# A graph network of two layers on one core: the eviction of a slot's products, moved behind the weighing of the next batch in layer 0

## The chip, the cores and the metric

One core of one Trainium2 chip. The metric is device time in microseconds (us) of one execution. Engines are named as in the profile: PE (TensorE matmuls; PEld are its weight loads), DVE (VectorE), ACT (ScalarE), POOL (GpSimd), SP (SyncE). A "q" behind an engine's name stands for its sequencer, which handles registers, waits and DMA issues.

## The reference

Two layers of a relational graph convolution on 12,500 nodes of 128 features and 200,000 edges, sorted by destination, each with one of 8 relations; then a layer norm.

```python
def _rgcn_conv(x, src, dst, et, basis, comp, root, bias):
    W = jnp.einsum('rb,bio->rio', comp, basis)
    xw = jnp.einsum('ni,rio->nro', x, W)
    msgs = xw[src, et]
    seg = dst * N_REL + et
    summed = jax.ops.segment_sum(msgs, seg, num_segments=N_NODES * N_REL)
    cnt = jax.ops.segment_sum(jnp.ones((msgs.shape[0],), x.dtype), seg, num_segments=N_NODES * N_REL)
    mean = summed / jnp.maximum(cnt, 1.0)[:, None]
    agg = mean.reshape(N_NODES, N_REL, HIDDEN).sum(axis=1)
    return agg + x @ root + bias
...
for l in range(N_LAYERS):
    h_new = jax.nn.relu(_rgcn_conv(h, src, dst, edge_type, basis[l], comp[l], root[l], bias[l]))
    h = h_new + h
...
x = _layernorm(x + h, axis=-1)
```

## The kernel before

Per layer, a table `products` in DRAM holds x times W of every node and relation (1024 numbers a node). The 200,000 edges are 1563 tiles of 128. POOL gathers each tile's 128 rows from the table into one of 100 places of `ring` (L384, an indirect DMA of 128 x 512 bytes). The nodes are 98 windows of 128; a step joins one tile with one window that it reaches, and 8 steps are a batch: 208 batches a layer, 104 pairs.

A batch passes through three engines. ACT weighs (`weigh_batch`, L610): it scales the tile in the ring by one over its edge's count and writes it to `rows`, 8 activations of 128x128. DVE builds one-hot matrices (`four_steps`, L1000, four steps at a time). PE multiplies `rows` with `onehot` (`scatter`, L794) into four banks, two per batch. DVE adds each step's 128x128 to the window's columns of `aggT` (`add_step`, L1010). `rows`, `onehot` and the banks hold two batches.

Within layer 0 the windows that are complete are turned into layer 1's table on the way. A slot is one window's turn: DVE makes the new features (`new_nodes`, L1028 and L1029: hnew and hT) once the batch before has been added; PE multiplies hnew with layer 1's weights, two products of 128x512 into banks 4 and 5 (L809), and with the root weights into bank 6 (L813); ACT copies the two products to a buffer (`keep_slots`, L624), evicts the root product with the bias to `aggT` (L627), and issues the store of 512 KB to layer 1's table (L630). Three buffers (the halves of `S`, and `third`) take turns: ahead of a slot's copies ACT waits until the store three slots back has landed and tells POOL of it (L621). In the sparse batches 0 to 191 each odd batch has one slot, in batches 192 to 207 each has two (`DENSE`), and the rest follow behind the last batch (`last_slots`). Which window a slot works on, and which columns and ring places a step uses, comes from tables in DRAM that each engine loads into registers (L600 on ACT for the 8 steps of a batch, L280 for a slot's column, L1014 on DVE).

All engines run their queues in order. The order on ACT before is: weigh batch b, and when b is odd, its slot, then weigh batch b + 1. On PE it is scatter of b, then the slot's products; on DVE it is one-hots of b with the adds of b - 1 between, then `new_nodes`. The loop bodies hold six batches (`UNROLL`); the first six batches stand ahead of the loop.

What ties the engines: ACT weighs step k of batch b once the tile has landed (semaphore `landed`) and PE has scattered that half of batch b - 2 (`scattered`). PE scatters once the rows are weighed, the one-hots made and batch b - 2 added. PE's products of a slot wait for hnew and for the copies of the slot before (`staged`, `agg_ready`). POOL gathers in groups of five, ten in flight; SP lets a group through (`pass_on`, L494 and L496) when the gathers ten back have landed and when ACT has weighed every step of the tiles that had the places before. The ring runs up to 90 tiles ahead of the weighing.

Of the kernel before, what the change touches and what calls it, by code (L numbers as in the profile page):

```python
# [16 lines left out]
def build(nc, x, srcT, src_tail, etT, et_tail, dst_ends, dst, et, basis, comp, root, bias, out):  # L17
# [11 lines left out]
    BATCHES = -(-(TILES + WINDOWS - 1) // BATCH)  # L29
# [22 lines left out]
    UNROLL = 6  # L52
    SLOT_BUFS = 3
    SPARSE = 192
    DENSE = 2
    assert SPARSE % UNROLL == 0 and UNROLL // 2 == SLOT_BUFS and SPARSE < BATCHES
    slot_batch = [b for b in range(1, SPARSE, 2)] + [b for b in range(SPARSE, BATCHES) for _ in range(DENSE)]
# [29 lines left out]
    with ExitStack() as ctx:  # L87
# [144 lines left out]
        layers = [Layer(n) for n in range(LAYERS)]  # L232
# [20 lines left out]
        def over_batches(eng, body, slots_of=None):  # L253

            for b in range(UNROLL):
                body(b, b, b >= 2)
                if slots_of and b % 2:
                    slots_of(b, b // 2, 1)
            turns = (SPARSE if slots_of else BATCHES) // UNROLL
            with eng.Fori(1, turns) as i:  # L260
                for u in range(UNROLL):
                    body(i * UNROLL + u, u, True)
                    if slots_of and u % 2:
                        slots_of(i * UNROLL + u, i * SLOT_BUFS + u // 2, 1, (u // 2, i))
            for b in range(turns * UNROLL, BATCHES):
                body(b, b % UNROLL, True)
                if slots_of:
                    slots_of(b, slot_batch.index(b), DENSE)

        def last_slots(slots_of):  # L270

            for j in range(IN_LOOP, SLOTS, BATCH):
                slots_of(BATCHES, j, min(BATCH, SLOTS - j))

        def buffer_of(j, known):

            return known or (j % SLOT_BUFS, j // SLOT_BUFS)

        def slot_columns(engine, j, n):
            _, cols = nc.values_load_multi_w_load_instructions(  # L280
                slot_col[bass.ds(j, n), :].rearrange("s a -> a s"), engines=[engine],
                min_val=0, max_val=(DUMMY + SLOT_BUFS - 1) * WIN, skip_runtime_bounds_check_because=TRUE_BY_SCHEDULE)
            return cols
# [246 lines left out]
        def _(act):  # L530
# [67 lines left out]
            def weigh_batch(L, b, u, late):  # L598

                _, v = nc.values_load_multi_w_load_instructions(  # L600
                    step_tile[bass.ds(b * BATCH, BATCH), :].rearrange("(a s) c -> a (s c)", a=1),
                    engines=[mybir.EngineType.Activation], min_val=0, max_val=(RING - 1) * P,
                    skip_runtime_bounds_check_because=TRUE_BY_SCHEDULE)
                for k in range(BATCH):
                    if k % 4 == 0:
                        act.wait_ge(L.landed, v[2 * (k + 3)] & COUNT_BITS)
                        act.nop(nofuse=True)
                        if late:
                            act.wait_ge(L.scattered, 2 * (b - 2) + k // 4 + 1)
                    s.activation(rows[0:R, u % 2 * BATCH + k, :], ring[0:R, bass.ds(v[2 * k + 1], P)], ACT.Copy,  # L610
                                 scale=relnorm[0:R, 1, bass.ds(b * BATCH + k, 1)]).then_inc(L.weighted, 1)

            def keep_slots(b, first, n, known=None):

                L = layers[1]
                cols = slot_columns(mybir.EngineType.Activation, first, n)
                for k in range(n):
                    j, (q, turn) = first + k, buffer_of(first + k, known)
                    if known or j >= SLOT_BUFS:
                        act.wait_ge(L.stored[q], turn * 16)  # L620
                        act.sem_inc(slot_landed, 1)  # L621
                    for half in range(2):
                        act.wait_ge(L.multiplied, j * 2 + half + 1)
                        s.activation(slot_stage[q][:, half * 512:(half + 1) * 512], bank[4 + half][:], ACT.Copy  # L624
                                     ).then_inc(L.staged, 1)
                    act.wait_ge(L.root_made, j + 1)
                    s.activation(aggT[:, bass.ds(cols[k], WIN)], bank[6][:, 0:WIN], ACT.Identity,  # L627
                                 bias=biasT[:, L.n:L.n + 1]).then_inc(L.agg_ready, 1)
                    act.wait_ge(L.staged, j * 2 + 2)
                    act.dma_start(products[1].rearrange("(n r) f -> n (r f)", r=RELS)[bass.ds(cols[k], WIN), :],  # L630
                                  slot_stage[q]).then_inc(L.stored[q], 16)

            act.wait_ge(tables_out, 48)
            act.wait_ge(slots_out, 16)
            over_batches(act, lambda b, u, late: weigh_batch(layers[0], b, u, late), keep_slots)
            last_slots(keep_slots)
            for j in range(SLOTS, SLOTS + SLOT_BUFS):
                act.wait_ge(layers[1].stored[j % SLOT_BUFS], 16 * (j // SLOT_BUFS))
# [450 lines left out]
```

## Time and profile before

| | us |
|---|---|
| runs: median of 3 | 6050.07 (6038.43 to 6347.18) |
| profiled execution | 6042.2 |
| its span, first to last instruction | 6040.4 |
| PE, PEld busy | 2313.3, 1774.8 |
| DVE busy | 1764.1 |
| ACT busy | 1556.2 |
| POOL busy | 3025.8 |

Busy time counts engine instructions alone; register work, waits and DMA issues of the sequencers stand outside it. No engine's share says what sets the end: the rows below look at single stretches.

### The profile page before, as it was taken

What the parts mean: (1) busy time and instruction counts of PE and PEld (TensorE: products, weight loads), DVE (VectorE), ACT (ScalarE), POOL (GpSimd) and SP (SyncE); (2) the same over time, 40 slices, a digit from 0 to 9 for tenths busy, and PEclk for the clock granted to TensorE, in tenths of its full rate; (3) what the DMA queues carried; (4) which work ended last, traced back from release to release, by engine and by line L of the source; (5) the groups of instructions that cost most, each with busy time, mean ns of one, the idle gap of its engine ahead of it and who ended that gap; (6) DMA issues with size and microseconds to landing.
All of it is one profiled execution on the core that took longest, in us unless ns stands there. A gap on an engine that the chain in (4) does not pass through costs nothing. (4 is left out here: it accounts for less than half of the span.)

```text
span 6040.4 us, 57825 instructions
## 1 busy us (share of the span) xinstructions
PE 2313.3 (38%) x9183; PEld 1774.8 (29%) x9183; DVE 1764.1 (29%) x5048; ACT 1556.2 (26%) x4450; POOL 3025.8 (50%) x3197
## 2 busy tenths in 40 slices
PE   7733223332332333233326574333333333333336
PEld 4322222222222222222224232322333332323326
DVE  7302222222222222222223112232333323332326
ACT  5522222222222222222224242222222222222224
POOL 0445544554454455444451415666666666666662
PEclk9866666666666666666667686555555555555557
DMA  7611111111111111111112342111111111111112
GB/s 239 221 35 53 52 51 54 53 53 53 53 53 53 55 54 53 55 50 52 52 53 89 106 183 82 43 42 43 42 43 45 43 44 42 44 44 44 43 43 86
DMA packets 196120, 392.32 MB, mean 65 GB/s; under 512 B 66394, under 2 KB 106378, under 8 KB 196050
## 3 DMA queue, kind: packets, MB, share of 16 engines
q0 software_dynamic: 101584, 209.20, 13.6%
q10 hardware_dynamic: 55060, 118.79, 5.1%
q1 hardware_dynamic: 39406, 63.57, 3.1%
q8 instruction: 22, 0.36, 0.0%
q14 instruction: 48, 0.39, 0.0%
HBM read 225.40 MB, written 165.93 MB: 65 GB/s over the span
## 5 line engine op out<-in xcount | busy, mean ns | idle before, releaser
L384 POOL DMA_INDIRECT ring<-products,idx x3000 | 2837.7, 946 | 2597.9 <-SPq L496 1507.8
L794 PE MATMUL bank<-onehot,rows 128*128 128x128 f32 x6656 | 1536.1, 412 | 3394.3 <-ACT rows L610 1828.5
L794 PEld LDWEIGHTS bank<-onehot,rows 128*128 128x128 f32 x6656 | 1363.4, 307 | 3562.8 <-issue 2215.1
L610 ACT ACTIVATE rows<-ring,relnorm 128x128 f32 x3328 | 1034.0, 388 | 2438.7 <-remote 1077.6
L1010 DVE TENSOR_TENSOR aggT<-aggT,bank 128x128 f32 x3328 | 953.1, 286 | 2268.5 <-issue 1230.8
L1000 DVE TENSOR_TENSOR onehot<-bank,relnorm 128x512 f32<-128x512 f32 x832 | 572.9, 689 | 1313.2 <-issue 1268.0
L809 PE MATMUL bank<-W,hnew 128*128 128x512 f32 x808 | 427.3, 651 | 144.5 <-issue 88.1
L624 ACT ACTIVATE S<-bank 128x512 f32<-128x512 f32 x270 | 153.8, 596 | 1159.6 <-remote 1073.8
L809 PEld LDWEIGHTS bank<-W,hnew 128*128 128x128 f32 x808 | 148.6, 207 | 280.5 <-issue 239.4
L624 ACT ACTIVATE third<-bank 128x512 f32<-128x512 f32 x134 | 76.0, 596 | 592.3 <-remote 539.2
L1028 DVE SCALAR_TENSOR_TENSOR hnew<-aggT,hT 128x128 f32 x202 | 59.0, 292 | 444.1 <-issue 302.4
L704 PE MATMUL bank<-W,hT 128*128 128x512 f32 x392 | 173.9, 599 | 7.8 <-ACT ring L565 6.9
L384 POOL DMA_INDIRECT ring<-products,idx_rest x126 | 119.2, 946 | 100.8 <-SPq L496 65.2
L565 ACT ACTIVATE ring<-bank 128x512 f32<-128x512 f32 x196 | 115.9, 597 | 62.5 <-PE bank L704 46.4
L813 PEld LDWEIGHTS bank<-hnew,rootW 128*128 128x128 f32 x404 | 77.8, 195 | 130.7 <-issue 123.6
L704 PEld LDWEIGHTS bank<-W,hT 128*128 128x128 f32 x392 | 73.4, 192 | 94.7 <-issue 87.8
L691 PE MATMUL bank<-onehot,relnorm 128*128 128x128 f32 x256 | 51.1, 354 | 108.4 <-issue 86.4
L813 PE MATMUL bank<-hnew,rootW 128*128 128x128 f32 x404 | 81.0, 283 | 23.6 <-issue 19.7
L627 ACT ACTIVATE aggT<-bank,biasT 128x128 f32 x202 | 74.3, 368 | 40.9 <-remote 40.9
L691 PEld LDWEIGHTS bank<-onehot,relnorm 128*128 128x128 f32 x256 | 43.5, 239 | 116.0 <-issue 99.4
L544 ACT ACTIVATE relnorm<-ident,rows 128x128 f32<-128x128 f32 x128 | 43.2, 397 | 130.7 <-remote 81.7
L430 POOL TENSOR_SCALAR aggT<-aggT 128x512 f32<-128x512 f32 x12 | 19.7, 1639 | 93.6 <-DVE aggT L1010 93.6
(150 smaller groups left out, 635.3 us busy)
## 6 DMA issues: line engine op xcount, KB each, us to landing
products<-S ACTq DMA_DIRECT2D x135, 512.0 KB
products<-ring SPq DMA_DIRECT2D x97, 512.0 KB
ring<-products,idx POOLq DMA_INDIRECT x3000
products<-third ACTq DMA_DIRECT2D x67, 512.0 KB
S<-x ACTq DMA_DIRECT2D x24, 256.0 KB, 4.5
onehot<-x ACTq DMA_DIRECT2D x24, 256.0 KB, 3.4
out<-S SPq DMA_DIRECT2D x24, 256.0 KB, 3.2
ring<-products,idx_rest POOLq DMA_INDIRECT x126
```

The costliest lines, as they stand in the source:

```text
L384: g.indirect_dma_start(out=ring[0:R, slot * P:(slot + 1) * P], out_offset=None, in_=products[L.n], in_offset=bass.IndirectOffsetOnAxis(ap= ...
L565: s.activation(stage[0:n, i % STAGES, half * 512:(half + 1) * 512], bank[T_BANKS[j % len(T_BANKS)]][0:n, :], ACT.Copy).then_inc(L.staged, 1)
L610: s.activation(rows[0:R, u % 2 * BATCH + k, :], ring[0:R, bass.ds(v[2 * k + 1], P)], ACT.Copy, scale=relnorm[0:R, 1, bass.ds(b * BATCH + k ...
L624: s.activation(slot_stage[q][:, half * 512:(half + 1) * 512], bank[4 + half][:], ACT.Copy).then_inc(L.staged, 1)
L627: s.activation(aggT[:, bass.ds(cols[k], WIN)], bank[6][:, 0:WIN], ACT.Identity, bias=biasT[:, L.n:L.n + 1]).then_inc(L.agg_ready, 1)
L691: t.matmul(bank[4 + q % 2][:, r % 4 * H:(r % 4 + 1) * H], diag[:, n % 8], basis_sb[:, l, b, :], start=(b == 0), stop=(b == BASES - 1)).the ...
L704: t.matmul(bank[banks[j % len(banks)]][0:w.stop - w.start, :], hT[:, w], W[:, L.n, half * 512:(half + 1) * 512], start=True, stop=True).th ...
L794: last = t.matmul(bank[2 * (u % PB) + k // 4][:, k % 4 * P:(k % 4 + 1) * P], rows[0:R, at, :], onehot[0:R, at, :], start=True, stop=True)
L809: t.matmul(bank[4 + half][:], hnew[:, q], W[:, 1, half * 512:(half + 1) * 512], start=True, stop=True).then_inc(L.multiplied, 1)
L813: t.matmul(bank[6][:, 0:WIN], rootW[:, 1, :], hnew[:, q], start=True, stop=True).then_inc(L.root_made, 1)
L1000: v.tensor_tensor(onehot[0:R, at:at + 4, :], seg_psum[0:R].unsqueeze(1).to_broadcast([R, 4, P]), keys, ALU.is_equal).then_inc(L.onehots, 1)
L1010: v.tensor_tensor(to, to, bank[2 * (u % PB) + k // 4][:, k % 4 * P:(k % 4 + 1) * P], ALU.add).then_inc(L.added, 1)
```

## The change

On ACT, the eviction of a slot (`keep_slots`) moves behind the weighing of the batch that follows, in all of layer 0. The odd batch's slot is then evicted behind the next even batch; a batch of two slots has both evicted behind the next batch's weighing, and the last batch's two directly behind it. Twelve batches, not six, stand ahead of the loop. The other engines' programs are the same.

```diff
             act.wait_ge(tables_out, 48)
             act.wait_ge(slots_out, 16)
-            over_batches(act, lambda b, u, late: weigh_batch(layers[0], b, u, late), keep_slots)
+            L = layers[0]
+
+            for b in range(2 * UNROLL):
+                weigh_batch(L, b, b, b >= 2)
+                if b and b % 2 == 0:
+                    keep_slots(b - 1, b // 2 - 1, 1)
+            with act.Fori(2, SPARSE // UNROLL) as i:
+                for u in range(UNROLL):
+                    weigh_batch(L, i * UNROLL + u, u, True)
+                    if u == 0:
+                        keep_slots(i * UNROLL - 1, i * SLOT_BUFS - 1, 1, (SLOT_BUFS - 1, i - 1))
+                    elif u % 2 == 0:
+                        keep_slots(i * UNROLL + u - 1, i * SLOT_BUFS + u // 2 - 1, 1, (u // 2 - 1, i))
+            for b in range(SPARSE, BATCHES):
+                weigh_batch(L, b, b, True)
+                keep_slots(b - 1, slot_batch.index(b - 1), slot_batch.count(b - 1))
+            keep_slots(BATCHES - 1, slot_batch.index(BATCHES - 1), DENSE)
             last_slots(keep_slots)
```

## Rows read from the trace of the kernel before

**Rows 1.** busy us (x instructions) per stage: PE, PEld, DVE, ACT, POOL; clock, DMA

```profile
1000.00:1500.00 500.00, 159.67 (x676) 128.70 (x675) 133.51 (x387) 108.41 (x331) 251.24 (x266) 0.65 0.18 53
...
4000.00:5000.00 1000.00, 351.15 (x1392) 303.01 (x1392) 303.28 (x874) 221.26 (x700) 619.27 (x655) 0.54 0.17 43
```

**Rows 2.** who waited for whom, 1000 to 3000 us: total us, times, longest

```profile
ACT S L624 <- remote: 730.5, 47, 16.9
POOL ring L384 <- SPq L496: 700.6, 72, 12.2
```

**Rows 3.** line L610, 1000 to 3000 us: xcount, ns min/median/max, first, last

```profile
L610 ACT ACTIVATE rows<-ring,relnorm x1112: 384/386/403, 1001.3 to 2985.7; 128x128 f32 x186
```

**Rows 4.** timeline of POOL: start us, duration us, ... [idle before <-what ended it]

```profile
1514.35 0.95 POOL L384 DMA_INDIRECT ring<-products,idx  x1 [9.92 <-SPq L496]
...
1531.85 0.94 POOL L384 DMA_INDIRECT ring<-products,idx  x1 [0.30 <-issue]
1543.05 0.95 POOL L384 DMA_INDIRECT ring<-products,idx  x1 [10.25 <-SPq L496]
```

**Rows 5.** timeline of ACT in the same pair of batches

```profile
1512.72 2.44 ACT L610 ACTIVATE rows<-ring,relnorm 128x128 f32 x8 [4.03 <-issue]
1517.47 2.44 ACT L610 ACTIVATE rows<-ring,relnorm 128x128 f32 x8 [2.31 <-issue]
1535.72 1.09 ACT L624 ACTIVATE third<-bank 128x512 f32<-128x512 f32 x2 [15.81 <-remote]
...
1536.96 0.34 ACTq L630 DMA_DIRECT2D products<-third  x1
1541.52 2.44 ACT L610 ACTIVATE rows<-ring,relnorm 128x128 f32 x8 [4.46 <-issue]
```

**Rows 6.** timeline of PE, same pair: the products of the slot

```profile
1522.82 2.37 PE L809 MATMUL bank<-W,hnew 128*128 128x512 f32 x4 [0.17 <-DVE hT L1029]
...
1525.03 0.38 PE L813 MATMUL bank<-hnew,rootW 128*128 128x128 f32 x2
```

**Rows 7.** timeline of DVE, same pair and the next

```profile
1518.39 1.54 DVE L1010 TENSOR_TENSOR aggT<-aggT,bank 128x128 f32 x4
1522.20 0.29 DVE L1028 SCALAR_TENSOR_TENSOR hnew<-aggT,hT 128x128 f32 x1 [2.26 <-issue]
...
1529.98 0.69 DVE L1000 TENSOR_TENSOR onehot<-bank,relnorm 128x512 f32<-128x512 f32 x1 [7.29 <-issue]
...
1545.12 1.55 DVE L1010 TENSOR_TENSOR aggT<-aggT,bank 128x128 f32 x4 [3.50 <-PE bank L794]
```

**Rows 8.** lines L280 and L600, 1500 to 1600 us: register work, ns min/median/max

```profile
L280 ACTq ALU_OP  x5: 15/712/713, 1521.5 to 1579.8; - x5
...
L280 DVEq ALU_OP  x3: 66/66/66, 1521.2 to 1577.8; - x3
...
L600 ACTq TENSOR_LOAD <-step_tile x7: 1920/1945/2187, 1510.4 to 1595.6; - x7
```

**Rows 9.** timeline of ACT in layer 1

```profile
4513.71 0.40 ACT L610 ACTIVATE rows<-ring,relnorm 128x128 f32 x1 [1.01 <-issue]
...
4524.38 1.28 ACT L610 ACTIVATE rows<-ring,relnorm 128x128 f32 x4 [8.84 <-remote]
...
4547.09 1.28 ACT L610 ACTIVATE rows<-ring,relnorm 128x128 f32 x4 [12.37 <-remote]
```

**Rows 10.** timeline of the first stretch of gathers: POOL, PE, ACT

```profile
421.37 0.95 POOL L384 DMA_INDIRECT ring<-products,idx  x1 [52.69 <-SPq L496]
...
426.64 1.98 PE L809 MATMUL bank<-W,hnew 128*128 128x512 f32 x4 [0.71 <-issue]
...
440.68 0.60 ACT L624 ACTIVATE S<-bank 128x512 f32<-128x512 f32 x1 [16.38 <-remote]
```

**Rows 11.** ACT lines, batches of two slots: busy us, mean ns | idle <-releasers

```profile
L624 ACT ACTIVATE S<-bank 128x512 f32<-128x512 f32 x36 | 21.5, 597 | 41.7 <-PE bank L809 40.2 <-issue 0.4
L624 ACT ACTIVATE third<-bank 128x512 f32<-128x512 f32 x20 | 11.9, 597 | 26.9 <-PE bank L809 26.3
```

## The prediction

> **What bounds the kernel now.** I first cut the span into stages. Layer 0's batches 0 to 191, 96 pairs with one slot each, hold nearly half of the time, and in them no engine is full: of 500 us POOL works 251, ACT 108, DVE 134, PE 160 [rows 1]. In layer 1, which weighs and scatters the same batches with no slots between them, POOL issues 655 gathers in 1000 us; in layer 0 it issues 266 in 500 [rows 1]. So a gather costs 1.53 us there and 1.88 us here. Something beside the gathers costs a fifth, and the list of waits names two candidates: POOL waits for SP's line L496 700.6 us in 2000, in 72 stops of 9.7 us, and ACT waits 15.5 us at a time ahead of the slot copies [rows 2]. SP passes groups of five gathers on only when ACT has weighed the tiles that held their ring places, so POOL's stop is ACT's lateness.
>
> The unit is a pair of batches with one slot. ACT weighed 1112 steps in the 2000 us, 69.5 pairs, 28.8 us each [rows 3]; the layer's 1563 gathers over 104 pairs are 15 a pair. The timelines then give the anatomy of one pair. I call the even batch A, the odd one B (its slot is made behind it), the next two A' and B'. POOL issues 15 gathers in a row, 1.25 us apart, from 1514.35 to 1532.79, and stands until 1543.05 [rows 4]: 18.4 + 10.3 us. ACT weighs A and B at 1512.72 and 1517.47, is through with B at 1519.91, and copies the slot's first product only at 1535.72; it issues the store until 1537.30, and weighs A' at 1541.52 [rows 5]. POOL starts 1.53 us after that. The stop of POOL is therefore a serial chain: 2.93 us from POOL's last gather to ACT's copy, 1.58 us of copies and store issue, 4.22 us of loading the next batch's values, 1.53 us until weights pass SP: 10.26 us.
>
> Why the copy starts so late decides the case. PE was through with both products at 1525.19 and with the root product at 1525.41 [rows 6]: ten microseconds before ACT went on. In the same time DVE, which had made hnew at 1522.20, took 7.29 us to reach its next onehot [rows 7], and an address addition on ACT took 712 ns where one on DVE ahead of that stretch took 66 [rows 8]. So while POOL issues gathers back to back, from some microseconds into the stretch on, the queues of ACT and DVE step at about 0.7 us an instruction and PE's completions aren't seen; all of it comes free 2.9 us after the last gather. I call that the release. Layer 1 has it too: ACT steps at 1.4 us a weighing at 4513.71 and resumes 4 at a time at 4524.38 and 4547.09, after 8.84 and 12.37 us of waiting [rows 9]. The eviction isn't short of work from PE; it sits on the wrong side of a release.
>
> **The change part by part.** It removes and adds no work: in each pair two copies, the bias eviction, a store issue and the loads are there as before. Moved behind the weighing of A' are the load of the slot's column, the wait for the store three slots back with its increment, two waits for products, one for the root, and the store on ACT's queue. The prologue of twelve batches instead of six lengthens the program, not its path; I cost it at nothing, and at most at one load of values a batch, 4 us x 6, if those came late.
>
> The order becomes A', evict B, B', A'', evict B'. Behind ACT's wait for B's products now stands B' instead of A', and POOL waits for that through SP. A' itself waits for the scatter of A, whose second half DVE could already add at 1518.39, 4.0 us into the stretch [rows 7], so nothing holds A' but stepping. PE's next product needs the staged copies of the slot before, and DVE's next hnew the root eviction two slots back; both sit ahead of B' on ACT, which PE and DVE wait for anyway, so I take them as covered (uncovered: the 1.58 us of the copies a pair).
>
> What it is worth hangs on whether B's products are seen before the stretch closes over them. Two ends:
>
> If they are not seen (held), ACT finishes A' and stands at the eviction until the release. Then come 1.58 + 4.22 + 1.53 us again, only B' is weighed in place of A': nothing gained, 0 us a pair.
>
> If they are seen, the eviction runs inside the stretch. From B's end, 5.6 us into it [rows 4, 5], the code has about 23 sequencer steps to the next weighing's first activation: 4 for the slot's column, 12 for waits, copies and the store, 7 for the values. At 0.71 us each [rows 8] that is 16.3 us, 21.9 us into the stretch, 0.5 us after the release (18.44 + 2.93 = 21.37). At 1.4 us [rows 9] half of it is left and the load of 4.22 us falls behind the release. POOL's stop would be 2.93 + 0.5 + 1.53 = 5.0 us or 2.93 + 4.22 + 1.53 = 8.7 us: 5.3 or 1.6 us gained; between them 3.4.
>
> Here a page bears on the load. Loads of the batch's values took 1.95 us for 16 registers, 122 ns each [rows 8]. The Trainium skill (Runtime: NRT & Kernel Launch, Instruction fetch mechanics) states about 200 ns a register even in bulk, 3.2 us for these, an estimate by which a load that moves into the stretch would be worth 1.25 us more a pair; the row decides, and the terms here go by it.
>
> When are products seen? At 4.0 us the scatter's end was; in the very first stretch, begun at 421.37, the slot's products ran from 426.64 to 428.62, 5.3 to 7.3 us in, and ACT copied the first at 440.68, 19.3 us in [rows 10]. The limit lies between 4.0 and about 6.3 us (half of those products' time). In the loop now the second product ends 10.8 us in [rows 4, 6]. With the change, A' has been weighed before the release, so DVE need not stand 3.50 us for its scatter as it does at 1545.12 [rows 7], and B' is the first weighing behind the release, 4.8 us sooner than now [rows 5]. The products of B' then end 3.5 to 4.8 us earlier, the first and the second between 5 and 7 us into the stretch: on the limit. And when they are seen, POOL restarts sooner, so that the next ones fall later in their stretch. I expect the pairs to alternate, half held and half not: (0 + 3.4) / 2 = 1.7 us a pair, 96 pairs, **163 us**, with ends 0 and 3.4 x 96 = 326 us.
>
> Batches 192 to 207, two slots each, run after most gathers: there the waits are plain. ACT stands 40.2 + 26.3 us for PE's slot products in 14 batches [rows 11], 4.75 us a batch. The change puts the next batch's weighing there. PE's two slots alone take 2 x 2.6 us [rows 6] ahead of its next scatter, so I count half of the wait as gone: 2.5 us x 16 = **40 us** (ends 0 and 4.75 x 16 = 76). Late slots at the layer's end and layer 1 keep their order: 0.
>
> The sum: 6042.2 us of the profiled execution (6040.4 of span and 1.8 around it; the median of the runs, 6050.1, lies 0.1% over it) minus 163 minus 40 is 5839: **5840 us**, 3.4% less.
>
> **The rivals.** Held (0.28): every pair's products miss the limit, and the eviction is a release later as now. For it: the first stretch of before, where hnew came early and the product still waited 19.3 us [rows 10]. Against it: 3.5 to 5 us of shift against a limit of 4.0 to 6.3. Only the 40 us stay: **6000 us**. The rule of the Trainium skill (Perfetto Trace Analysis, Identifying the Most-Contended Engine) to optimise the engine of highest occupancy first speaks for this outcome, as ACT isn't that engine; against it the trace shows POOL standing 9.7 us a pair for ACT [rows 2].
>
> As in layer 1 (0.12): every eviction falls inside the stretch, and the release finds ACT at a weighing. For it: layer 1 stops POOL far less, 1.53 us a gather, 22.9 us a pair [rows 1]. Against: DVE and ACT have the slots' work on top. The gain is at most 28.8 - 22.9 = 5.9 us a pair, 566 us, plus 40: 5440; with three quarters of it, **5580 us**.
>
> Two stops in a pair (0.12, slower): ACT stands at the eviction of B with only A' weighed behind the last release; then 7.5 gathers run out, POOL stops, the release frees the eviction, B' follows, POOL stops again. A pair then costs 18.4 + 4.5 (a stop as in layer 1, 22.9 - 18.4) + 10.3 = 33.2 us, 4.4 more. It decides once more than half of the pairs do it (held in one stretch, weighing at the release in the next); with all, +422 us, with half of them, +211 - 40: **6210 us**. Against it: ACT goes on to A'' without a wait when held, which refills the stretch to 15 gathers.
>
> The forecast has 0.48.
>
> **How the numbers follow.** The range reaches from both stops gaining 3.4 us a pair with 50 us (5666) to held with nothing in the late batches (6040): **5660 to 6045**, which leaves out most of the layer-1 case and the slower one. A measurement of this kernel tells about 2%, 121 us, from no change. Faster by more needs 0.85 us a pair beside the 40: most of the forecast (0.45) and all of the layer-1 case, **0.57**; within 2%: held and the rest, **0.31**; slower **0.12**.
>
> **What would show it.** In the timeline of ACT the slot's copies stand behind two weighings, in about half of the pairs less than 21 us into a stretch and the rest at the release. POOL's stop falls from 9.7 us to about 8 in the mean, still some 15 gathers a stretch. The wait of ACT ahead of L624 falls in 192 to 207. DVE's add behind the release no longer waits for PE. I am wrong if the copies all stay at the release (held), if stretches of 5 or 10 gathers become common (two stops), or if the stepping begins at another point of the stretch than now.

## The result: the time falls to 0.93 of before, twice the gain forecast

The changed kernel takes 5604.2 us in the median (5592.0 to 5624.3, 8 runs) beside 6039.4 us before: a ratio of **0.9285** (95% 0.9268 to 0.9302), 435 us less between the medians. The forecast was 5840 us, its range 5660 to 6045. The profiled execution of after took 5584.1 us, its span 5582.3.

In the changed file the lines behind the edit stand 16 lower: the slot's products are L825, the scatter L810, the DVE adds L1026. ACT's L610, L624, L627 and POOL's L384 keep their numbers.

Where the time went is read from ACT's first weighing of each stage (us; the last three columns are experiments told below):

| stage | before | after | before, gathers 1.55 us apart | after, 1.55 us apart | after, 1.47 us apart |
|---|---|---|---|---|---|
| start to batch 0 | 419.0 | 422.5 | 290.9 | 290.4 | 296.8 |
| batches 0 to 192 | 2758.4 | 2336.5 | 2249.8 | 2249.1 | 2129.9 |
| 192 to 207 | 192.0 | 153.2 | 190.9 | 174.1 | 166.7 |
| 207 to layer 1 | 285.6 | 288.8 | 172.6 | 175.6 | 175.1 |
| layer 1, 0 to 207 | 2307.5 | 2305.7 | 2313.2 | 2312.2 | 2199.4 |

So 422 us came out of the pairs (4.4 us each) and 39 out of the batches of two slots.

The stretches of [rows 1], in after (busy us and instructions of PE, PEld, DVE, ACT, POOL; clock, DMA share, GB/s): POOL issues 308 gathers where it issued 266, in layer 1 655 as before.

```profile
1000.00:1500.00 500.00, 202.12 (x768) 151.49 (x768) 149.32 (x442) 132.48 (x388) 290.85 (x308) 0.63 0.22 62
4000.00:5000.00 1000.00, 353.50 (x1392) 304.80 (x1392) 301.45 (x868) 217.50 (x692) 617.87 (x655) 0.53 0.17 43
```

ACT's weighings of after between 1000 and 2700 us, beside [rows 3]: the same 1112 steps, 69.5 pairs, in 1682 us in place of 1984, 24.2 us a pair.

```profile
L610 ACT ACTIVATE rows<-ring,relnorm x1112: 384/386/403, 1001.4 to 2683.3; 128x128 f32 x186
```

The waits of after in the same 1700 us (us, times, longest), beside [rows 2]: POOL stood 35% of the stretch and now stands 23%; ACT's wait for the slot's products in S, put down to what the trace calls remote, was 37% and is 3%.

```profile
POOL ring L384 <- SPq L496: 391.0, 72, 9.4
...
ACT S L624 <- remote: 59.3, 12, 8.3
```

The anatomy of a pair, POOL and then ACT in after, beside [rows 4, 5]. The stretch begun at 1517.50 finds A' weighed at 1520.36; the slot of B is copied at 1523.70, 6.2 us into the stretch, where before it was copied 21.4 us in; values are loaded inside the stretch, and at 1536.83, 0.6 us behind POOL's last gather, ACT weighs. POOL's stop is 4.25 us. The next pair shows the other face: copies at 7.2 and 12.1 us into the stretch and the root eviction at 17.8, each late, none held to the release.

```profile
1517.50 0.94 POOL L384 DMA_INDIRECT ring<-products,idx  x1 [4.86 <-SPq L496]
...
1535.26 0.94 POOL L384 DMA_INDIRECT ring<-products,idx  x1 [0.30 <-issue]
1540.45 0.94 POOL L384 DMA_INDIRECT ring<-products,idx  x1 [4.25 <-SPq L496]
```

```profile
1520.36 2.44 ACT L610 ACTIVATE rows<-ring,relnorm 128x128 f32 x8 [2.91 <-issue]
1523.70 1.08 ACT L624 ACTIVATE third<-bank 128x512 f32<-128x512 f32 x2 [0.90 <-issue]
...
1536.83 0.40 ACT L610 ACTIVATE rows<-ring,relnorm 128x128 f32 x1 [11.74 <-issue]
...
1547.70 0.60 ACT L624 ACTIVATE S<-bank 128x512 f32<-128x512 f32 x1 [1.97 <-PE bank L825]
1552.59 0.60 ACT L624 ACTIVATE S<-bank 128x512 f32<-128x512 f32 x1 [4.29 <-remote]
1558.29 0.37 ACT L627 ACTIVATE aggT<-bank,biasT 128x128 f32 x1 [5.10 <-remote]
```

PE's products of these two slots, beside [rows 6], end 6.5 and 7.9 us into their stretch, in place of 10.8.

```profile
1521.98 1.98 PE L825 MATMUL bank<-W,hnew 128*128 128x512 f32 x4 [1.80 <-DVE hT L1045]
...
1546.40 1.98 PE L825 MATMUL bank<-W,hnew 128*128 128x512 f32 x4 [1.98 <-DVE hT L1045]
```

DVE's adds behind the release, which waited 3.50 us for PE [rows 7], wait no more:

```profile
1540.15 1.54 DVE L1026 TENSOR_TENSOR aggT<-aggT,bank 128x128 f32 x4
```

Over all stretches of 15 gathers from 560 us to batch 192 (82 in after, 89 before), medians: products end at 7.5 us (before 10.0), first copy 8.7 (21.4), second 10.1 (21.9), root eviction 12.9 (22.4), POOL's stop 5.6 (10.3). No eviction of after had its first copy at the release.

ACT between the weighings of 192 and 206, beside [rows 11] (busy us, mean ns, idle before): 68.6 us of idle time ahead of the copies became 40.3.

```profile
L624 ACT ACTIVATE S<-bank 128x512 f32<-128x512 f32 x36 | 20.3, 587 | 30.7 <-PE bank L825 15.6 <-remote 15.1
L624 ACT ACTIVATE third<-bank 128x512 f32<-128x512 f32 x18 | 10.2, 588 | 9.6 <-PE bank L825 7.3 <-issue 2.3
```

### The profile page after: what moved, and what is told of

It is laid out like the page before. It is cut to its first block and busy times, and to the rows that moved or that the text cites. A ratio compares the mean times of both kernels' runs of the same rounds, so it can differ in the third digit from the quotient of the medians.

```text
span 5582.3 us, 57773 instructions
## 1 busy us (share of the span) xinstructions
PE 2357.0 (42%) x9183; PEld 1754.6 (31%) x9183; DVE 1748.1 (31%) x5048; ACT 1573.2 (28%) x4450; POOL 3019.5 (54%) x3197
## 5 line engine op out<-in xcount | busy, mean ns | idle before, releaser
L384 POOL DMA_INDIRECT ring<-products,idx x3000 | 2831.5, 944 | 2161.8 <-SPq L496 1095.3
L810 PE MATMUL bank<-onehot,rows 128*128 128x128 f32 x6656 | 1489.9, 399 | 2758.1 <-DVE onehot L1016 1425.3
L810 PEld LDWEIGHTS bank<-onehot,rows 128*128 128x128 f32 x6656 | 1313.1, 295 | 2925.6 <-DVE onehot L1016 1954.5
L610 ACT ACTIVATE rows<-ring,relnorm 128x128 f32 x3328 | 1036.5, 388 | 2885.0 <-remote 1390.1
L1026 DVE TENSOR_TENSOR aggT<-aggT,bank 128x128 f32 x3328 | 951.5, 286 | 1773.8 <-issue 1205.6
L825 PE MATMUL bank<-W,hnew 128*128 128x512 f32 x808 | 517.5, 772 | 275.1 <-issue 118.0
L825 PEld LDWEIGHTS bank<-W,hnew 128*128 128x128 f32 x808 | 168.9, 233 | 441.7 <-issue 385.0
L624 ACT ACTIVATE S<-bank 128x512 f32<-128x512 f32 x270 | 158.8, 595 | 455.5 <-remote 177.3
L384 POOL DMA_INDIRECT ring<-products,idx_rest x126 | 119.0, 944 | 88.6 <-SPq L496 52.7
L829 PEld LDWEIGHTS bank<-hnew,rootW 128*128 128x128 f32 x404 | 94.5, 237 | 165.9 <-issue 157.1
L627 ACT ACTIVATE aggT<-bank,biasT 128x128 f32 x202 | 73.6, 365 | 219.5 <-remote 151.0
L624 ACT ACTIVATE third<-bank 128x512 f32<-128x512 f32 x134 | 78.7, 595 | 194.7 <-issue 126.4
L829 PE MATMUL bank<-hnew,rootW 128*128 128x128 f32 x404 | 92.8, 317 | 25.8 <-issue 21.0
```

The costliest lines, as they stand in the source:

```text
L384: g.indirect_dma_start(out=ring[0:R, slot * P:(slot + 1) * P], out_offset=None, in_=products[L.n], in_offset=bass.IndirectOffsetOnAxis(ap= ...
L810: last = t.matmul(bank[2 * (u % PB) + k // 4][:, k % 4 * P:(k % 4 + 1) * P], rows[0:R, at, :], onehot[0:R, at, :], start=True, stop=True)
L825: t.matmul(bank[4 + half][:], hnew[:, q], W[:, 1, half * 512:(half + 1) * 512], start=True, stop=True).then_inc(L.multiplied, 1)
L829: t.matmul(bank[6][:, 0:WIN], rootW[:, 1, :], hnew[:, q], start=True, stop=True).then_inc(L.root_made, 1)
L1026: v.tensor_tensor(to, to, bank[2 * (u % PB) + k // 4][:, k % 4 * P:(k % 4 + 1) * P], ALU.add).then_inc(L.added, 1)
```

## The experiments

The diffs are shortened to the lines that matter: the batches ahead of the loops and some calls are left out, and what `over_batches` or a constant stands for is written out.

### Where the gain comes from: each part alone

e1_sparse, diff to after:

```diff
             for b in range(SPARSE, BATCHES):
                 weigh_batch(L, b, b, True)
-                keep_slots(b - 1, slot_batch.index(b - 1), slot_batch.count(b - 1))
-            keep_slots(BATCHES - 1, slot_batch.index(BATCHES - 1), DENSE)
+                if b == SPARSE:
+                    keep_slots(b - 1, slot_batch.index(b - 1), 1)
+                keep_slots(b, slot_batch.index(b), DENSE)
```

> The change in batches 0 to 191 alone; batches 192 to 207 evict both slots behind their own weighing, as before. The traces of before and after put 422 us of the 435 gained between the first weighing and that of batch 192 (2758.4 us before, 2336.5 after) and 39 us between the weighings of 192 and 207 (192.0 and 153.2). Theory (two independent gains): 6039 - 422 = 5617 to 5645 us, and 192 us again between the weighings of 192 and 207. Rival (the sparse batches gain only because the late ones free something, or the twelve batches ahead of the loop bring it): the split comes out otherwise, under 300 us gained here.

Measured: 5653.8 us, ratio 0.9363 (0.9348 to 0.9379); 204.6 us from 192 to 207.

e2_dense, diff to before:

```diff
             for b in range(SPARSE, BATCHES):
                 weigh_batch(L, b, b, True)
-                keep_slots(b, slot_batch.index(b), DENSE)
+                if b > SPARSE:
+                    keep_slots(b - 1, slot_batch.index(b - 1), DENSE)
+            keep_slots(BATCHES - 1, slot_batch.index(BATCHES - 1), DENSE)
```

> The change in batches 192 to 207 alone; the loop over batches 0 to 191 and the six batches ahead of it are as before. Theory (two independent gains): 39 us gained, 6000 us, the weighings of 192 to 207 span some 153 us. Rival (the late gain needs the early one): no change, 6040 us.

Measured: 5996.1 us, ratio 0.9916 (0.9893 to 0.9940), less than 2% but clear of 1; 143.5 us from 192 to 207, 48.5 less than before. The two gains, 6.4% and 0.8%, add up to 7.2%, beside 7.15% for the whole change.

### What the stop consists of, and what holds the eviction

e3_values, diff to before, calls the eviction inside `weigh_batch`, behind the load:

```diff
+                    if between and k == 0:
+                        between()
                     if k % 4 == 0:
                         act.wait_ge(L.landed, v[2 * (k + 3)] & COUNT_BITS)
```

> The order of after, but the eviction stands between the load of the next batch's values and its weighing: load of A', eviction of B, weighing of A'. So the load of 4.2 us has left the chain behind the release, and nothing is weighed ahead of the eviction. Theory (products that end by some 10 us into a stretch of gathers are seen inside it, later ones only at the release): B is the second weighing behind the release as before, its products end 10 us into the stretch, the copies stay at 21.4 us; POOL's stop falls by the load alone, from 10.3 to about 6.2 us, 4.0 x 96 = 385 us: 5650 us. Rival (the load is not what the stop consists of; it only fills time until something else frees ACT): 6000 to 6040 us. Rival (a weighing must stand ahead of the eviction): 6040 us.

Measured: 5688.4 us, ratio 0.9418 (0.9402 to 0.9433). The copies stay at 21.5 us, products at 10.2 us, POOL's stop is 6.9 us. ACT, then POOL: the weighing follows the eviction at once, and POOL 1.5 us after it begins.

```profile
1510.69 1.08 ACT L626 ACTIVATE S<-bank 128x512 f32<-128x512 f32 x2 [16.08 <-remote]
...
1512.63 2.44 ACT L612 ACTIVATE rows<-ring,relnorm 128x128 f32 x8 [0.60 <-issue]
```

```profile
1514.16 0.94 POOL L384 DMA_INDIRECT ring<-products,idx  x1 [6.49 <-SPq L496]
```

So the stop is the serial chain that the prediction read, and the load is a third of it, with the eviction still held. This order, in which no copy is made inside a stretch, already gives 3.3 of the change's 4.4 us a pair (2439.9 us from batch 0 to 192).

e4_late, diff to after on PE (the prologue and the late batches accordingly):

```diff
                 for u in range(UNROLL):
                     scatter(L, i * UNROLL + u, u)
-                    if u % 2:
-                        multiply_slots(i * UNROLL + u, i * SLOT_BUFS + u // 2, 1, (u // 2, i))
+                    if u == 0:
+                        multiply_slots(i * UNROLL - 1, i * SLOT_BUFS - 1, 1, (SLOT_BUFS - 1, i - 1))
+                    elif u % 2 == 0:
+                        multiply_slots(i * UNROLL + u - 1, i * SLOT_BUFS + u // 2 - 1, 1, (u // 2 - 1, i))
```

> ACT as in after; on PE the products of the slot of B are made behind the scatter of A' in place of ahead of it (batches 0 to 191), so they end later in the stretch, by one scatter of some 2.5 to 4 us: about 11 us in, where after has them at 7.5 us in the median and before at 10.0. Theory (products must end by some 10 us into the stretch to be seen in it): most evictions are held until the release again, with the store and the load of the values behind it; POOL's stop is near 10 us and the time 5950 to 6010 us. Rival (distance: one weighing more between the weighing of B and its eviction is enough, whenever the products come): 5600 to 5640 us. Rival (the slot's chain through DVE and PE sets the pair): over 6040 us.

Measured: 5964.7 us, ratio 0.9874 (0.9858 to 0.9891): held again (2720.8 us from batch 0 to 192, 0.4 us a pair gained), though one weighing stands ahead of the eviction. PE, then ACT, in the stretch begun at 1535.83: both products end 7.7 us in, the copy comes 21.4 us in.

```profile
1541.63 1.88 PE L825 MATMUL bank<-W,hnew 128*128 128x512 f32 x4
```

```profile
1538.07 2.45 ACT L610 ACTIVATE rows<-ring,relnorm 128x128 f32 x8 [2.20 <-issue]
1557.25 1.08 ACT L624 ACTIVATE S<-bank 128x512 f32<-128x512 f32 x2 [16.73 <-remote]
```

Distance alone is worth nothing, then. But the products end 7.7 to 10.5 us in here (80% of the stretches) and are held, and 5.3 to 9.6 us in after and are seen: the time in the stretch alone doesn't decide either.

e8_halves, diff to after inside `scatter`:

```diff
                 for k in range(BATCH):
+                    if between and k == 4:
+                        between()
```

> ACT as in after; on PE the products of the slot of B stand between the two halves of the scatter of A' (batches 0 to 191). In the run with late products (behind the whole scatter) they ended 9.2 us into the stretch (7.7 to 10.5) and every eviction was held until 21.4 us; in after they end at 7.5 us (5.3 to 9.6, single ones at 10.7 to 11.2) and none was held. The two bands overlap, so the time alone doesn't part them; what differs is that PE has the scatter of A' to do behind the products in after, and nothing in the run with late products and in before. Theory (a product's completion reaches ACT inside a stretch when PE goes on working behind it, and at the release when PE then stands still): the products end at about 8.5 us, are seen, POOL's stop is 5 to 6.5 us: 5600 to 5680 us. Rival (the time in the stretch decides, with a limit near 8 us): most are held, 5850 to 5970 us.

Measured: 5805.5 us, ratio 0.9605 (0.9564 to 0.9646), between the two. Products end at 9.2 us, first copies spread from 7.9 to 21.4 us, and in 22 of 87 stretches the second copy stands 5.0 us behind the first, the time of four gathers. ACT in the stretch begun at 1245.20:

```profile
1252.80 0.60 ACT L624 ACTIVATE S<-bank 128x512 f32<-128x512 f32 x1 [3.31 <-issue]
1256.00 0.60 ACT L624 ACTIVATE S<-bank 128x512 f32<-128x512 f32 x1 [2.61 <-remote]
1261.02 0.37 ACT L627 ACTIVATE aggT<-bank,biasT 128x128 f32 x1 [4.42 <-remote]
```

e10_work, diff to before, behind the root product:

```diff
+                    if n == 1:
+                        for m in range(8):
+                            last = t.matmul(bank[0][:], ident[:], W[:, 1, 0:512], start=(m == 0), stop=(m == 7))
+                        last.then_inc(spun, 1)
+                        pe.wait_ge(spun, j + 1)
```

> The kernel before, with ACT's order of before; behind the root product of each slot of batches 0 to 191 PE does eight more 128x512 products of constants into a bank that is free until the next scatter, about 7 us of work, and waits for them. They compute nothing that is used. Theory (completions are seen when PE goes on working behind them): the products still end 10 us into the stretch, but ACT copies them at 10 to 17 us in place of 21.4, and POOL's stop falls from 10.3 to between 5 and 8 us: 5600 to 5850 us, with nothing but useless work added. Rival (the time in the stretch decides): copies at 21.4 us, 6040 us. Rival (more work on PE only delays the scatter): over 6040 us.

Measured: 6053.3 us, ratio 0.9997 (0.9979 to 1.0015). My theory fell: PE works on until 17.3 us into the stretch begun at 1519.50, and the copy comes at 21.45 us. PE, then ACT:

```profile
1529.77 7.03 PE L819 MATMUL bank<-W,ident 128*128 128x512 f32 x16
```

```profile
1540.95 1.09 ACT L625 ACTIVATE third<-bank 128x512 f32<-128x512 f32 x2 [15.88 <-remote]
```

e11_hnew, diff to before, for the slots of batches 0 to 191 (batches of two slots keep the old lines). The eviction waits for DVE's new nodes in place of PE's products, and copies a constant tile; the slots' results are left out:

```diff
-                        act.wait_ge(L.multiplied, j * 2 + half + 1)
+                        act.wait_ge(h_made, j + 1)
...
-                                     bank[4 + half][:], ACT.Copy
+                                     W[:, 1, half * 512:(half + 1) * 512], ACT.Copy
...
-                    act.wait_ge(L.root_made, j + 1)
+                    act.wait_ge(h_made, j + 1)
```

> The kernel before, with ACT's order of before. In batches 0 to 191 the eviction no longer waits for PE's products and copies a constant tile in their place (the result is not the reference's); it waits for DVE's new nodes alone, which stand 7.9 us into the stretch of gathers where the products end at 10.0. PE still makes the products. Theory (the completion is held back on its way from PE; ACT itself could go on): ACT copies at 8 to 14 us into the stretch, at the slow pace of its queue, POOL's stop falls from 10.3 to 5 to 7 us: 5600 to 5750 us. Rival (whatever a waiting ACT waits for, it is not woken before the release): the copies stay at 21.4 us, 6040 us.

Measured: 5654.0 us, ratio 0.9322 (0.9288 to 0.9356), and 2368.6 us from batch 0 to 192: 390 of the change's 422 us. With before's order and no wait for PE, ACT copies 14.2 us into a stretch in the median (80% between 9.4 and 17.7). In the one begun at 1504.04 it copies 10.1 us in, and what follows runs on at its slow pace:

```profile
1507.44 2.44 ACT L610 ACTIVATE rows<-ring,relnorm 128x128 f32 x8 [2.58 <-issue]
1514.15 1.15 ACT L624 ACTIVATE third<-W 128x512 f32<-128x512 f32 x2 [4.27 <-issue]
```

DVE's completion isn't held: in the median of 87 stretches the copy begins 0.03 us behind the new nodes, however late they come. In the stretch begun at 1453.91 that is 16.3 us in. DVE, then ACT:

```profile
1469.91 0.28 DVE L1030 SCALAR_TENSOR_TENSOR hT<-aggT,hT  x1
1470.23 1.15 ACT L624 ACTIVATE S<-W 128x512 f32<-128x512 f32 x2 [10.60 <-issue]
```

So neither ACT nor its waits are stopped; what is held is PE's completion on its way to it.

### What is left to gain by the order

e5_two, diff to after in the loop (prologue accordingly):

```diff
-                    if u == 0:
+                    if u == 1:
                         keep_slots(i * UNROLL - 1, i * SLOT_BUFS - 1, 1, (SLOT_BUFS - 1, i - 1))
-                    elif u % 2 == 0:
-                        keep_slots(i * UNROLL + u - 1, i * SLOT_BUFS + u // 2 - 1, 1, (u // 2 - 1, i))
+                    elif u % 2:
+                        keep_slots(i * UNROLL + u - 2, i * SLOT_BUFS + u // 2 - 1, 1, (u // 2 - 1, i))
```

> In batches 0 to 191 the slot of B is evicted two weighings later, behind the weighing of B', so its products are a stretch old when ACT comes to them; batches 192 to 207 as in after. Theory (what is left of POOL's stop in after, 5.6 us, is the eviction and load that run late in the stretch at the slow pace, first weighing 3.7 us behind the last gather): ACT evicts early in the stretch at full pace, has the values loaded at the release and weighs 2.9 us behind the last gather or earlier; the stop falls to 4.5 us as in layer 1, 1.0 x 96: 5500 to 5520 us. Rival (the eviction lies inside the stretch already, its place there is worth nothing): 5600 us. Rival (PE makes the next product only behind the copies, DVE the next nodes behind the root eviction, and both are now late): over 5650 us.

Measured: 5580.4 us, ratio 0.9226 (0.9203 to 0.9249). POOL's stop is 5.25 us in the median where I expected 4.5; the place inside the stretch is worth 12 us in batches 0 to 192.

e12_pair, diff to e5_two:

```diff
-                _, v = nc.values_load_multi_w_load_instructions(
-                    step_tile[bass.ds(b * BATCH, BATCH), :].rearrange("(a s) c -> a (s c)", a=1),
+                if u % 2 == 0:
+                    _, pair[0] = nc.values_load_multi_w_load_instructions(
+                        step_tile[bass.ds(b * BATCH, 2 * BATCH), :].rearrange("(a s) c -> a (s c)", a=1),
...
+                v = pair[0][u % 2 * 2 * BATCH:(u % 2 + 1) * 2 * BATCH]
```

> The version with the eviction two weighings later, and the values of a pair of batches in one load of 32 registers in place of two loads of 16, in both layers. Theory (what is left of POOL's stop is ACT's sequencer work at the slow pace inside the stretch): some seven steps of 0.7 us fewer a pair, of which a third ends up on the path: 1.5 us x 200 pairs in the two layers, 5280 us. Rival (the load lies beside waiting time and costs nothing): 5580 us. Rival (the one load of 32 registers, about 4 us, now stands wholly behind the release): over 5650 us.

Measured: 5597.2 us, ratio 0.9227 (0.9198 to 0.9257). Nothing changes in layer 0 (2323.9 us from batch 0 to 192, 2324.4 in e5_two), and layer 1 loses 33 us (2348.0 beside 2315.2). Fewer steps save no time here, though the gathers also break up otherwise: 49 of 100 stretches hold 15 of them, in e5_two 83 of 90.

### The distance of the gathers

All of these add to `gather` a memset of the tile `pad`, which has as many columns as the label says; n counts the gathers before this one:

```diff
+                pool.wait_ge(padded, n)
+                pool.nop(nofuse=True)
+                g.memset(pad[:], 0.0).then_inc(padded, 1)
                 g.indirect_dma_start(out=ring[0:R, slot * P:(slot + 1) * P], out_offset=None, in_=products[L.n],
```

> After, with one small memset (128x32) and a wait for the one before it on POOL ahead of each gather of both layers: the gathers come further apart, by an estimated 0.2 to 0.4 us where they are 1.25 us apart now. Theory (the queues of ACT, DVE and SP step slowly because the gathers follow each other without a pause): with the pause the slow steps become rare, ACT weighs through the stretch, the ring fills less often to a stop, and a pair costs 15 x 1.55 = 23.3 us and little more: 5500 to 5650 us. Rival (each gather slows the others for as long as it runs, whatever its distance): the pause is added, 0.3 x 3126 = 940 us at most, less what the stops give back: 5900 to 6500 us.

> After, with a memset of 128x384 on POOL ahead of each gather in both layers, where the memset of 128x32 (0.14 us) vanished in the 0.3 us between gathers and left their distance at 1.25 us. Here the distance should grow to about 1.5 us, an estimate from the memset of 0.14 us with 12 times the columns. Theory (the other queues step slowly because gathers follow each other without a pause): slow steps become rare, the stops of POOL shrink to under 2 us, 15 x 1.5 = 22.5 us and little more a pair: 5450 to 5600 us. Rival (each gather slows the others however far apart): 15 x 0.25 us more a pair in both layers, 200 x 3.75 = 750 us, less what the stops give back: 5900 to 6350 us.

> After, with a memset of 128x256 ahead of each gather. With 128x384 (0.43 us) the gathers came 1.55 us apart, no step of ACT, DVE or SP in the gathers of layer 0 took over 400 ns, POOL stopped for less than 2 us at a time, and the run took 5273 us with POOL the bound. From 0.14 us for 32 columns and 0.43 for 384 the memset here takes about 0.33 us and the distance is 1.44 us. Theory (the others are held up only when gathers come faster than about 1.42 us: 15 of them drain in 18.4 + 2.9 us): still no slow steps, and 0.11 us less a gather, some 3000 gathers: 4950 to 5050 us. Rival (the threshold lies above 1.44 us): slow steps and stops are back, 5450 to 5600 us.

> After, with a memset of 128x128 ahead of each gather: memset about 0.22 us, distance about 1.33 us, under the 1.42 us at which 15 gathers and their drain of 2.9 us would balance. Theory (a backlog that grows by the difference): the slow steps begin later in a stretch than now and the stops are shorter but there: 5200 to 5500 us. Rival (any pause is enough; 128x32 failed since it left the distance at 1.25 us): no slow steps, 4800 to 5000 us.

> After, with a memset of 128x320 ahead of each gather: about 0.38 us of memset and a distance of 1.50 us, between 1.44 us (5344 us, slow steps from about 10 us into a stretch) and 1.55 us (5273 us, no slow step, POOL the bound). Theory (a threshold between 1.44 and 1.55 us, above which only POOL's own pace counts): either no slow steps and 0.05 x 3000 = 150 us less than 5273, 5120 us, or slow steps here and there and 5250 to 5320 us; the second if the threshold lies above 1.50 us. Rival (what the slow steps cost grows slowly with the pace, without a threshold): 5300 us.

> After, with a memset of 128x288 ahead of each gather: distance about 1.47 us, between 1.44 us (5344 us, 504 of 7821 of ACT's register and wait instructions take over 400 ns) and 1.50 us (5118 us, 1 of 7972). Theory (a sharp threshold just above 1.44 us): no slow steps and 0.027 x 3000 = 80 us less than 5118: 5040 us. Rival (the threshold lies at 1.48 to 1.50 us): slow steps and stops return, 5150 to 5300 us.

Measured, all with the order of after. The last column counts the register and wait instructions of ACT's queue that took over 400 ns, of all such while gathers run:

| columns | memset us | distance us | time us | ratio (95%) | over 400 ns on ACT |
|---|---|---|---|---|---|
| none | - | 1.25 | 5604 | 0.9285 (0.9268 to 0.9302) | 880 of 7792 |
| 32 | 0.14 | 1.25 | 5606 | 0.9260 (0.9237 to 0.9282) | 1066 of 7792 |
| 128 | 0.22 | 1.33 | 5539 | 0.9167 (0.9145 to 0.9189) | 807 of 7792 |
| 256 | 0.33 | 1.44 | 5344 | 0.8836 (0.8818 to 0.8853) | 504 of 7821 |
| 288 | 0.35 | 1.47 | 5040 | 0.8393 (0.8372 to 0.8414) | 0 of 7972 |
| 320 | 0.38 | 1.50 | 5118 | 0.8425 (0.8411 to 0.8439) | 1 of 7972 |
| 384 | 0.43 | 1.55 | 5273 | 0.8705 (0.8684 to 0.8726) | 0 of 7972 |

The run with 32 columns was to widen the distance by 0.2 to 0.4 us and didn't, so it serves as the control: wait and memset are there, the distance isn't, and the time stays. POOL in it, then POOL with 288 columns:

```profile
1521.86 0.14 POOL L390 MEMSET pad<- 128x32 f32 x1
1522.16 0.95 POOL L391 DMA_INDIRECT ring<-products,idx  x1 [0.17 <-POOL pad L390]
1523.10 0.15 POOL L390 MEMSET pad<- 128x32 f32 x1
1523.42 0.95 POOL L391 DMA_INDIRECT ring<-products,idx  x1 [0.17 <-issue]
```

```profile
1499.90 0.35 POOL L390 MEMSET pad<- 128x288 f32 x1
1500.42 0.95 POOL L391 DMA_INDIRECT ring<-products,idx  x1 [0.17 <-issue]
1501.37 0.36 POOL L390 MEMSET pad<- 128x288 f32 x1
1501.89 0.95 POOL L391 DMA_INDIRECT ring<-products,idx  x1 [0.16 <-issue]
```

Between 1.44 and 1.47 us the state changes as a whole: the slow steps are gone, and POOL is no longer stopped by SP. The run with 256 columns, at 1.44 us, was expected at 4950 to 5050 us and missed that. From 1.47 us on only the distance counts: 0.03 us more cost 39 us in layer 1 (2199.4, then 2238.2 with 320 columns) and as much in layer 0. The runs stand on several chips, on which before took 6002 us (288 columns) to 6078 (320); by the ratios the two lie 0.3% apart. Windows with 288 columns; POOL's count holds the memsets, so 334 gathers in 500 us and 667 in 1000, where after has 308 and 655:

```profile
1000.00:1500.00 500.00, 215.97 (x844) 169.19 (x844) 167.19 (x487) 140.89 (x422) 435.94 (x668) 0.64 0.23 67
3000.00:4000.00 1000.00, 353.82 (x1415) 312.23 (x1413) 313.23 (x883) 222.32 (x704) 870.02 (x1333) 0.52 0.18 44
```

f3_before384 puts the same memset into the kernel before.

> The kernel before, ACT's order of before, with the memset of 128x384 ahead of each gather: the distance of 1.55 us at which no slow steps were seen. Theory (the change gains 422 us in batches 0 to 191 only because gathers back to back hold the completion of the products back until 2.9 us after the last one; without that the order matters little): copies follow the products within 1 to 2 us, batches 0 to 191 cost as with the change and the same pause, and the order keeps only the late batches' 39 to 60 us: 5300 to 5340 us. Rival (the order itself shortens ACT's chain by a load and an eviction a pair): 1 to 2 us a pair more, 5400 to 5500 us.

Measured: 5287.6 us, ratio 0.8742 (0.8727 to 0.8758), beside 5272.6 (0.8705) with the change. Batches 0 to 192 take 2249.8 us with the old order and 2249.1 with the new one. ACT with the old order, and PE: the products end at 1510.37, the second copy stands 0.04 us behind.

```profile
1509.29 0.60 ACT L631 ACTIVATE S<-bank 128x512 f32<-128x512 f32 x1 [3.94 <-PE bank L816]
1510.41 0.60 ACT L631 ACTIVATE S<-bank 128x512 f32<-128x512 f32 x1 [0.52 <-PE bank L816]
```

```profile
1507.34 3.03 PE L816 MATMUL bank<-W,hnew 128*128 128x512 f32 x4
```

ACT's wait instruction ahead of the copies, 1000 to 2500 us, ns min/median/max, in the kernel before and in this run:

```profile
L621 ACTq EVENT_SEMAPHORE  x53: 6/701/738, 1004.4 to 2495.1; - x53
L628 ACTq EVENT_SEMAPHORE  x63: 17/17/17, 1009.5 to 2484.6; - x63
```

Together with e11_hnew this shows the cause of the gain. Once the hold is gone, by the pace of the gathers or by not waiting for PE, the old order runs the pairs as the new one does (2249.8 beside 2249.1 us; 2368.6 beside 2336.5); with the hold the new order is worth 422 us. At 1.55 us POOL itself fills the time, so a smaller gain of the order on ACT, if there is one, would not show there.

## Why the prediction was wrong

**What bounds the kernel** was right. POOL's stop is ACT's lateness, a serial chain from the last gather over eviction and load to the weighing: taking the load alone out of it (e3_values) shortened the stop from 10.3 to 6.9 us, beside 6.2 expected. That the eviction isn't short of work but on the wrong side of a release was right too, and e11_hnew shows that PE's completion is what is held.

**The failed step is "I expect the pairs to alternate, half held and half not": 1.7 us a pair, 163 us.** It rested on a limit between 4.0 and about 6.3 us into the stretch, up to which products are seen. No such limit holds: products that ended 5.3 to 9.6 us in (80% of the pairs) were seen inside the stretch in after, one that ended 11.2 us in was copied from 13.5 us on, while e4_late held those that ended 7.7 us in. I had taken the limit's upper end from one stretch, the first [rows 10]; why its product waited, no run shows. The measured gain is 4.4 us a pair.

**The seen end was mis-sized as well.** I put the stop between 5.0 and 8.7 us and took the middle, 3.4 us gained. The stop is 5.4 us in the mean (391.0 us in 72 stops), near the best end, as in the stretch shown, where the load fits into the stretch at 0.7 us a step. All pairs seen, at the middle, would have given 326 + 40, 5676 us, which lies in the range; both errors together left it.

**The shift of the products** was forecast at 3.5 to 4.8 us and measured at 2.5 (10.0 to 7.5). The DVE add that no longer waits came as said.

**Batches 192 to 207** were right: 40 us forecast, 39 measured, 48.5 alone (e2_dense). That half of the wait would go was a choice between two ends; 28.3 of 68.6 us went.

**The rivals.** What happened is "as in layer 1", which had a chance of 0.12 and 5580 us: 24.3 us a pair, layer 1 having 22.9. My reason against it, that DVE and ACT have the slots' work on top, counts for little, as that work now lies in time that POOL's gathers fill anyway. Held is what e4_late did, on the other order of PE, and it gained 0.4 us a pair where the rival said nothing. Two stops a pair came in single places (7 of the 93 stretches from 560 us on had ten gathers).

The Trainium skill (Perfetto Trace Analysis, Optimization Strategy) says to look at the gaps of the engine in question and at what ends them. The trace agrees: POOL's stops fell from 9.7 us in the mean [rows 2] to 5.4 in after, about as much as the 4.4 us gained a pair. Its 200 ns a register (Runtime: NRT & Kernel Launch, Instruction fetch mechanics), gives an estimate of 4.22 + 1.25 = 5.5 us for a load taken out of the chain. The trace doesn't agree: the load took 122 ns a register [rows 8], and in e3_values the stop fell by 3.4 us, nearer to the row's 4.22.

**Open.** Why the same product times are seen in after and held with the late products isn't settled: neither PE's idleness (e10_work) nor the distance on ACT (e4_late) nor the time alone accounts for it. The moment at which ACT comes to the copy doesn't either: in e4_late its last step ahead of it began within 8 us in 12 of 86 stretches, and all were held; in after it began later than 9 us in 24 of 82, and all were copied by 13.0 us. What in the chip carries the completions, and why gathers 1.25 us apart hold it up, no run here shows. None changed the ten gathers in flight, and every timed execution was also recorded, so a part of the recording in the hold isn't ruled out.

## What to carry to other kernels

When several engines step slowly at once and come free together, look for the one that doesn't slow down, and try giving it a pause before an order is changed: here a memset of 0.35 us ahead of each gather, whose result nobody reads, took the kernel from 0.9285 to 0.839 of before (5604 to 5040 us), more than the change itself. A limit for a stall that is read from one stretch isn't a limit; count the stretches on both sides of it first. And try the cause itself (here the pace) on the old and on the new version: that showed that in the pairs the order was a way around the stall. With the gathers 1.55 us apart it is worth 17 us, in batches 192 to 207 (190.9 to 174.1).

## What the runs showed of the hardware

- Indirect gathers of 128 rows 1.25 us apart hold up the queues of ACT, DVE and SP and the completions of PE. At 1.47 us no register or wait instruction of ACT or DVE takes over 400 ns, and 7 of 2768 on SP (352 of 2766 in after). An estimate from before's rows, (18.44 + 2.93) / 15 = 1.42 us, was short of it: at 1.44 us slow steps remained.
- The gathers' data don't pile up. Over 89 stretches of before, the last DMA packet of the first gather and that of the fifteenth end alike, 2.2 us after their gather began (medians). So all data have moved 1.3 us behind POOL's last gather, 1.7 us ahead of the copy at the release.
- The hold costs beyond the pairs: the first weighing came at 297 us in place of 423, and layer 1 began 175 us behind batch 207 in place of 289.
- In e8_halves delayed steps of ACT often came 5.0 us apart, the time of four gathers: the two copies in 22 of 87 stretches, a copy and the root eviction from 1256.00 to 1261.02. Why, no run shows.
